# Third layer's focus: dropping the five smallest of each head by a running count of ties, part of it on GpSimd, with the two lanes ordered anew

## What was changed

MAX8 stays. In place of the 64 MATCH_REPLACE8 of a focus and the copy there are operations on whole tiles (128 x 1024). With `limit` the fifth smallest magnitude of a head (negated), GpSimd forms `above = z - limit`: positive where the value is dropped, zero at a tie with the limit, negative where it is kept. VectorE counts how many of the five are equal to the limit, marks the ties, counts them along each head by a scan (`within` is 0 at the first place of a head, so that the count starts anew), and marks what is kept; GpSimd multiplies the mark by the values. So a focus goes VectorE, GpSimd, VectorE, GpSimd, TensorE. Two small memsets of ones on GpSimd are gone. `WEAVE` and `END` are other strings, and the steps of a focus lie otherwise over the pieces.

```diff
...
+GRAIN = 2.0 ** -120
...
-WEAVE = ("fffffsfffsffsffsffssffffsfsffssffsfsfsffsfssfsffsfsffsffsfsfsfssssfssfsfsfffffssfsfsfsfsfsfsfsfsffsf"
...
+WEAVE = ("fffffffssfffsffsfsfsfffffsffssfffssffssfsssffsfsffsffsffsfsfsffssssssfsfssfffffsfssffsfsfsffsfsffsfs"
...
+END = ("fffffsffsffsfffsffssffffsfffssfffssfsfsfsfsffsffffsffffffffsfsfffffffsffffffsfffsffsffffsfsfsfsfsssf"
...
+        within = sb("within", [P, NT * D], BF16)
...
-        def focus_space(ar):
-
-            yin = ar.take(NT * NH * 19).rearrange("p (t h n) -> p t h n", t=NT, h=NH)
-            yout_ = ar.take(NT * NH * 19)
-            yout = yout_.rearrange("p (t h n) -> p t h n", t=NT, h=NH)
+        def focus_space(f, ar):
+            f.above = heads(ar.take(NT * D))
+            fa_ = ar.take(NT * D)
             fb_ = ar.take(NT * D)
-            top8 = fb_[:, 0:NT * NH * 8].rearrange("p (t h n) -> p t h n", t=NT, h=NH)
-            return yin, yout, v3(yout_[:, 0:NT * D], NT), v3(fb_, NT), top8
-
-        yin, yout, fa, fb, top8 = [None, None], [None, None], [None, None], [None, None], [None, None]
+            limit_ = ar.take(NT * NH * 6)
+            f.fa, f.fb, f.z = v3(fa_, NT), v3(fb_, NT), heads(fa_)
+            f.top8 = heads(fb_[:, 0:NT * NH * 8])
+            f.counts, f.count, f.ym = fb_, heads(fb_), heads(fb_)
+            f.same, f.drop = heads(limit_[:, 0:NT * NH * 5]), limit_[:, NT * NH * 5:]
...
+            g.memset(heads(within[:, :])[:, :, 0:1], 0.0).then_inc(setup_step, 1)
+            g.memset(heads(within[:, :])[:, :, 1:DK], 1.0).then_inc(setup_step, 1)
...
+            def over_limit(i, n):
+                f = focuses[i]
+                pool.wait_ge(limit_found[i], n + 1)
+                g.tensor_tensor(f.above, f.z, f.top8[:, :, 4:5].broadcast_to([P, NT * NH, DK]), ALU.subtract).then_inc(over_ready[i], 1)
+                pool.wait_ge(over_ready[i], n + 1)
+            def sparse(i, n):
+                f = focuses[i]
+                pool.wait_ge(kept_marked[i], n + 1)
+                g.tensor_tensor(f.ym, f.above, f.z, ALU.mult).then_inc(sparse_ready[i], 1)
+                pool.wait_ge(sparse_ready[i], n + 1)
...
-                g.memset(yin[0][:, :, :, 16:19], 1.0).then_inc(ones_ready, 1)
...
+                yield "c25"
+                over_limit(0, b)
+                yield "c31"
+                sparse(0, b)
...
-                yield "xt4"
-                got(pool, (b, "xT4", 0))
-                g.memset(yin[h_][:, :, :, 16:19], 1.0).then_inc(q_ones_ready, 1)
-                pool.wait_ge(q_ones_ready, b + 1)
+                focus = before(b, 1, 1)
+                yield "qf8"
+                over_limit(h_, focus)
+                yield "qf11"
+                sparse(h_, focus)
...
-            def focus(i, n, ones_set, ones):
+            def focus(i, n):
+                f = focuses[i]
+                limit = f.top8[:, :, 4:5]
                 dve.wait_ge(log_ready[i], n + 1)
                 link(V.tensor_scalar(fa[i], fa[i], col("focus"), None, ALU.mult))
                 yield
...
                 dve.wait_ge(focus_exp[i], NT * (n + 1))
                 link(V.reciprocal(fco[i], psumm[i]))
                 link(V.tensor_tensor(fco[i], fco[i], fsum[i], ALU.mult))
-                dve.wait_ge(ones_set, ones)
                 yield
                 for t in range(NT):
-                    ins = V.tensor_scalar(yin[i][:, t, :, 0:DK], fb[i][:, t, :].rearrange("p (h n) -> p h n", h=NH),
-                                          fco[i][:, t:t + 1], None, ALU.mult)
+                    ins = V.tensor_scalar(fa[i][:, t, :], fb[i][:, t, :], fco[i][:, t:t + 1], None, ALU.mult)
                     if t == NT - 1:
                         link(ins)
                     yield
-                for t in range(NT):
-                    for h in range(NH):
-                        ins = V.max(top8[i][:, t, h, :], yin[i][:, t, h, 0:DK])
-                        if h % 4 == 3:
-                            if (t, h) == (NT - 1, NH - 1):
-                                link(ins)
-                                link(V.memset(top8[i][:, :, :, 5:8], 1.0))
-                            yield
-                for t in range(NT):
-                    for h in range(NH):
-                        ins = V.match_replace(yout[i][:, t, h, :], top8[i][:, t, h, :], yin[i][:, t, h, :], 0.0)
-                        if h % 4 == 3:
-                            if (t, h) == (NT - 1, NH - 1):
-                                link(ins)
-                            yield
-                V.tensor_copy(ym[i].rearrange("p t (h n) -> p t h n", h=NH), yout[i][:, :, :, 0:DK]).then_inc(sparse_ready[i], 1)
+                for h in range(NT * NH):
+                    ins = V.max(f.top8[:, h, :], f.z[:, h, :])
+                    if h % 4 == 3:
+                        if h == NT * NH - 1:
+                            ins.then_inc(limit_found[i], 1)
+                            dve.wait_ge(limit_found[i], n + 1)
+                        yield
+                link(V.tensor_tensor(f.same, f.top8[:, :, 0:5], limit.broadcast_to([P, NT * NH, 5]), ALU.is_equal))
+                link(V.reduce_sum(f.drop, f.same, AX_X))
+                yield
+                dve.wait_ge(over_ready[i], n + 1)
+                link(V.tensor_scalar(f.count, f.above, 0.0, GRAIN, ALU.is_equal, ALU.mult))
+                link(V.scalar_tensor_tensor(f.count[:, :, 0], f.drop, -GRAIN, f.count[:, :, 0], ALU.mult, ALU.add))
+                link(V.tensor_tensor_scan(f.counts, within[:, :], f.counts, 0.0, ALU.mult, ALU.add))
+                V.tensor_tensor(f.above, f.count, f.above, ALU.is_gt).then_inc(kept_marked[i], 1)
...
-                    if r not in (2, 3):
+                    if r not in (2, 3, 27, 28, 29):
...
-                    for _ in range(1 if f < 3 else 5 if f == 3 else 4 if f < 12 else 1):
+                    for _ in range({3: 5, 4: 4, 5: 4, 6: 4, 7: 4, 9: 0, 11: 0, 12: 0}.get(f, 1)):
...
```

More of the change, by code:

```diff
@@ L141 @@
 SECOND += [f"m{m}" for m in range(6)] + ["y70", "y71"]
-WEAVE = ("fffffsfffsffsffsffssffffsfsffssffsfsfsffsfssfsffsfsffsffsfsfsfssssfssfsfsfffffssfsfsfsfsfsfsfsfsffsf"
[L143 to L149, removed]
+WEAVE = ("fffffffssfffsffsfsfsfffffsffssfffssffssfsssffsfsffsffsffsfsfsffssssssfsfssfffffsfssffsfsfsffsfsffsfs"
+         "fffffsffsffsfsfsfsfffsffsffsfffffsffsffsffffffssfsfsfsfffssfffsfsffsfffsfsfsffsfsfffsffsffsfsfssfsff"
+         "ssfsfffsfsfssfsfsffsfsfsfffssfffsfsfffs")
+END = ("fffffsffsffsfffsffssffffsfffssfffssfsfsfsfsffsffffsffffffffsfsfffffffsffffffsfffsffsffffsfsfsfsfsssf"
+       "sffffffsffffffffffsfffffffffffsfsffffsffffffffffsfffffffffffffsfffsfsfsffsffsfsfsffsfffffffffsfsffss"
+       "fsfsfffffffffsssfsffsfssfsssfffsfffffsffsffsssfffsfsfsfsffsffsffsffsffsfffsfsffffsfffssffffsfffsfsfs"
+       "fsffffffsffssfsfsfffsfffffffffff")
 assert WEAVE.count("f") == len(FIRST) and WEAVE.count("s") == len(SECOND)
@@ L359, in network, with heads @@
         PT1 = v3(ar.take(NT * 256), NT)
-        def focus_space(ar):
-            yin = ar.take(NT * NH * 19).rearrange("p (t h n) -> p t h n", t=NT, h=NH)
-            yout_ = ar.take(NT * NH * 19)
-            yout = yout_.rearrange("p (t h n) -> p t h n", t=NT, h=NH)
+        def focus_space(f, ar):
+            f.above = heads(ar.take(NT * D))
+            fa_ = ar.take(NT * D)
             fb_ = ar.take(NT * D)
-            top8 = fb_[:, 0:NT * NH * 8].rearrange("p (t h n) -> p t h n", t=NT, h=NH)
-            return yin, yout, v3(yout_[:, 0:NT * D], NT), v3(fb_, NT), top8
-        yin, yout, fa, fb, top8 = [None, None], [None, None], [None, None], [None, None], [None, None]
+            limit_ = ar.take(NT * NH * 6)
[3 more added lines that the diff above has]
+            f.same, f.drop = heads(limit_[:, 0:NT * NH * 5]), limit_[:, NT * NH * 5:]
+        def heads(ap):
+            return ap.rearrange("p (h n) -> p h n", h=NT * NH)
+        class Focus:
+            pass
+        focuses = (Focus(), Focus())
         ar = Area(one, ONE)
@@ L373, in network @@
         V2 = ar.take(NT * 2 * 132).rearrange("p (t c n) -> p t c n", t=NT, c=2)
-        yin[0], yout[0], fa[0], fb[0], top8[0] = focus_space(ar)
+        focus_space(focuses[0], ar)
         ar = Area(one, ONE)
@@ L385, in network @@
         ar = Area(two_, TWO)
-        yin[1], yout[1], fa[1], fb[1], top8[1] = focus_space(ar)
+        focus_space(focuses[1], ar)
+        fa, fb = [f.fa for f in focuses], [f.fb for f in focuses]
         ym = fb
@@ L425, in __init__ @@
                 self.hid7 = v3(t[:, 4096:4096 + 6 * S], 6)
-        space = (Space(one, ONE, 0), Space(two_, TWO, 3 * NT * NH * 19 - NT * (NH * 19 - D)))
+        space = (Space(one, ONE, 0), Space(two_, TWO, 3 * NT * D + NT * NH * 6))
         ps = stack.enter_context(nc.psum_tensor("ps", [P, 8, 512], F32))
@@ L473, in network @@
         ones_ready = sem("ones_ready")
-        q_ones_ready = sem("q_ones_ready")
+        limit_found = [sem(f"limit_found{i}") for i in range(2)]
```

(21 more changed lines are left out.)

## The computation

```python
    H = 16; HD = 16; KEEP = 11
    def _focus(x, focusing_factor):
        x = jnp.abs(jnp.where(x >= 0, x, LEAKY_SLOPE * x)) + EPS
        nrm = x.mean(axis=-1, keepdims=True)
        return jax.nn.softmax(jnp.log(x) * focusing_factor, axis=-1) * nrm
    def _topk_sparsify(x):
        c = x.shape[-1]
        flat = x.reshape(-1, c)
        _, idx = jax.lax.top_k(jnp.abs(flat), KEEP)
        ...
        return (flat * mask).reshape(x.shape)
    ...
    q = _focus(q @ Wq.T, focusing_factor)
    k = _focus(k @ Wk.T, focusing_factor)
    qh, kh, vh = (_to_heads(q), _to_heads(k), _to_heads(v))
    qh = _topk_sparsify(qh)
    kh = _topk_sparsify(kh)
    k_mean = kh.mean(axis=1)
    z_inv = jnp.einsum('bnd,bd->bn', qh, k_mean) + EPS
    kv = jnp.einsum('bnc,bnd->bcd', kh / sqrt_l, vh / sqrt_l)
    y = jnp.einsum('bnc,bcd->bnd', qh, kv) / z_inv[..., None]
```

## Where the time went without the edit

| | |
|---|---|
| time, median of 3 (lowest to highest) | 1725.81 us (1722.31 to 1727.75) |
| profiled execution: time, span | 1724.68 us, 1722.9 us |
| TensorE clock granted, mean | 0.923 |
| busy: PE / DVE / ACT / POOL | 1551.7 (90%) / 1101.9 (64%) / 512.8 (30%) / 218.2 us (13%) |
| chain of work that ended last, by engine | PE 73%, DVE 16%, ACT 4%, issue 3%, DMA 3%, POOL 2% |
| the same, DVE lines with the largest shares | two L1893 2%, ps L1952 1%, small L1784 1% |

### Profiler output for the unedited kernel

One profiled execution on the slowest core, in us unless ns is written; L12 is line 12 of the kernel. 1 busy time (PEld: TensorE's weight loads), 2 busy tenths in 40 slices (PEclk: granted clock), 3 DMA queues, 4 the chain that ended last, 5 costly groups with the idle time before them and its releaser, 6 DMA issues.

```text
span 1722.9 us, 25327 instructions
## 1 busy us (share of the span) xinstructions
PE 1551.7 (90%) x8382; PEld 1041.7 (60%) x8382; DVE 1101.9 (64%) x4708; ACT 512.8 (30%) x1126; POOL 218.2 (13%) x339
## 2 busy tenths in 40 slices
PE   7998998889999799798999879888998978898898
PEld 3565555557866556456867546445667756685554
DVE  3655767775567875776466776677667676435552
ACT  2326113223352221323353221323342222222220
POOL 2001002020120211002020110200111020203010
PEclk9999999688999899788999999857899998899999
DMA  9000111035521103005641101100054430662100
GB/s 366 2 21 30 56 52 50 1 103 161 183 85 40 61 16 104 26 1 182 201 132 37 68 28 65 65 1 1 25 183 138 129 107 19 196 205 89 37 31 13
DMA packets 42464, 142.54 MB, mean 83 GB/s; under 512 B 4832, under 2 KB 20192, under 8 KB 39904
## 3 DMA queue, kind: packets, MB, share of 16 engines
q1 hardware_dynamic: 39264, 132.53, 22.8%
q0 software_dynamic: 3072, 8.39, 1.4%
HBM read 123.74 MB, written 17.17 MB: 82 GB/s over the span
## 4 chain that ended last, share of the span: by engine, by line
PE 73%; DVE 16%; ACT 4%; issue 3%; DMA 3%; POOL 2%; SPq 0%; DVEq 0%; POOLq 0%; ACTq 0%
PE ps L562 41%; PE ps L716 4%; PE ps L650 3%; PE ps L739 3%; PE ps L568 2%; PE ps L665 2%; PE ps L863 2%; PE ps L699 2%; DVE two L1893 2%; ACT one L1569 2%; PE ps L577 2%; PE ps L646 1%; PE ps L935 1%; DVE ps L1952 1%; DVE small L1784 1%
## 5 line engine op out<-in xcount | busy, mean ns | idle before, releaser
L562 PE MATMUL ps<-xnT,ring 128*128 128x512 f32 x544 | 252.0, 612 | 3.3 <-DVE two L1834 1.2
L1569 ACT ACTIVATE one<-ps,small 128x288 f32<-128x288 f32 (+2 forms) x256 | 104.9, 459 | 244.4 <-DVE small L1952 244.3
L562 PEld LDWEIGHTS ps<-xnT,ring 128*128 128x128 f32 x544 | 104.0, 195 | 121.6 <-issue 114.4
L562 PE MATMUL ps<-ring,two 128*128 128x256 f32 x516 | 130.4, 398 | 10.5 <-DVE two L2350 8.0
L1952 DVE CUSTOM_DVE_ANT_0 ps<-ps,constb 128x288 f32<-128x288 f32 (+2 forms) x256 | 99.5, 430 | 49.5 <-PE ps L650 36.5
L562 PE MATMUL ps<-two,ring 128*128 128x128 f32 (+1 forms) x768 | 113.3, 302 | 6.7 <-DVE two L2284 6.4
L1367 POOL TENSOR_SCALAR small<-small 128x4 f32<-128x4 f32 x44 | 12.9, 293 | 833.8 <-DVE small L1787 833.8
L562 PEld LDWEIGHTS ps<-ring,two 128*128 128x128 f32 x516 | 98.2, 199 | 30.6 <-DVE two L2350 9.7
L863 PEld LDWEIGHTS ps<-small,onesk 128*128 128x128 f32 x384 | 64.8, 191 | 76.8 <-DVE small L2033 53.4
L1977 DVE COPY one<-ps 128x512 f32<-128x512 f32 (+1 forms) x144 | 85.6, 595 | 39.5 <-PE ps L665 34.3
L650 PE MATMUL ps<-one 32*128 32x288 f32 (+1 forms) x384 | 76.0, 476 | 37.1 <-ACT one L1569 25.6
(11 more groups left out here) (354 smaller groups left out, 2958.0 us busy)
## 6 DMA issues: line engine op xcount, KB each, us to landing
ring<-in_experts SPq DMA_DIRECT2D x60, 768.0 KB, 4.5
ring<-in_first SPq DMA_DIRECT2D x16, 1024.0 KB, 4.7
ring<-in_first SPq DMA_DIRECT2D x12, 768.0 KB, 4.3
ring<-in_wint SPq DMA_DIRECT2D x12, 768.0 KB, 4.2
ring<-in_second SPq DMA_DIRECT2D x8, 768.0 KB, 4.6
two<-slots_in SPq DMA_DIRECT2D x9, 640.0 KB, 6.0
slots_out<-two SPq DMA_DIRECT2D x45, 128.0 KB, 4.4
ring<-in_second SPq DMA_DIRECT2D x8, 512.0 KB, 3.8
```

Of the source, the lines that this page charges most:

```text
L562: ins = T.matmul(out_, lhs(k), rhs(k), start=start and k == ks[0], stop=stop and k == ks[-1])
L1569: taken(A(probs[:, slot_of(u), j, 0:WIN[qt]], psb((b, "S", u, j))[:, 0:WIN[qt]], ACT.Exp, bias=nm[:, u % 2, j:j + 1], scale=-1.0), (b, "S" ...
```

## On the chip

Change in run time: +1.2%.

The changed kernel takes 1743.08 us (median of 6, 1736.66 to 1747.62) against 1726.66 us for the kernel before: a ratio of 1.0119, 95% interval 1.0089 to 1.0148. It is slower, where the prediction had 1708 us. Measured a second time on another chip the ratio is 1.0152 (1.0105 to 1.0200).

What follows compares the result with a forecast made beforehand. It took TensorE, busy 90%, to head the chain, with VectorE holding 16%. Of some 40 us of removed work on the path, two thirds (27 us) less a third for waits left 18 us: 1708 us, range 1690 to 1726 us.

Steps and rivals of the forecast that it cites:

- 80 us freed: VectorE, all eight focuses: gives up about 10 of 14.7 us a focus, two thirds, or 80 us.
- 40 us on the path: Replacements on the chain that ended last: some 30 us in the queries' focuses in `two`, 9.5 us in the last focus.
- the 18 us of the forecast: Whole kernel: two thirds of 40 us is 27 us, less a third for waits, leaves 18 us won.
- VectorE would give up 117.6 us: VectorE: the 512 removed replacements and their value loads sum to 117.6 us, or 14.7 us a focus.
- the new operations take about 4.8 us a focus: VectorE: three passes over a 1024-element tile at 1.22 us each and three small operations, about 4.8 us a focus.
- The other 30 us: Queries' focuses in `two`: the removed line holds about 2% of the span, some 30 us, on the chain.
- the last focus would win 5 us: Last focus, nothing beside it: 14.7 us become 4.8 + 4.7 us and four handovers, some 5 us won.
- a third of the gain, 9 us: Taken back from 27 us for waits on GpSimd and new limits in the new order, mainly TensorE's own queue.
- GpSimd's passes cost latency alone: GpSimd, 13% busy: two added tensor_tensor passes of 2.36 us each cost only latency.
- they would hold the queries' focuses: Way to slower: handovers to GpSimd hold VectorE and TensorE over 5 us in each queries' focus; chance of slower 0.15.
- the new order would lose elsewhere: Other half of the way to slower: the new order loses elsewhere what the old had fitted; chance of slower 0.15.
- the warned-of loss (to 1735 us): Whole kernel: GpSimd handovers holding the queries' focuses plus the new order's losses end near 1735 us; chance of slower 0.15.

## Afterwards

### Why the prediction was wrong

The changed kernel is slower by 1.2% (1743.08 against 1726.66 us) where 1708 us was forecast. The main cause: the new focus brings its last operations to VectorE in two undivided pieces, the tie marks with their sum (2.6 us) and the count, scan and mark (4.5 us), in the middle of the first layer's coordinate descent, whose rounds go back and forth between VectorE and TensorE in about 0.9 us. Two rounds of every batch become about 2.9 and 4.8 us long, TensorE waits for the row sum with which VectorE begins a round, and in the first batch it then ran 11.2 us at the lower of its two clock levels (granted 0.51). Of the 2.6 us, 1.6 are a wait of VectorE for GpSimd's subtraction (the tie marks took 2.11 us, 0.49 without it). With the old order kept, the new focus cost 2.0%; the same focus with these pieces begun after the subtraction and dealt out over the rounds, mostly 256 elements at a time, cost 0.2% (interval -0.06 to 0.48%). TensorE's wait for the row sums was 13.4 us before, 31.1 us with the pieces whole and 13.5 us with them dealt out, both in the old order. How much of this is the size of the pieces and how much the wait for GpSimd, no run separates.

The second cause is the new order. Given to the old focus it cost 1.8%, with new waits of TensorE in the two middle stages (those in which one batch is in the first lane and the batch before it in the second), among them 4.1 us and 4.0 us at two sets of transposes in one stage. With the new focus it gives a part back: the changed kernel waits 20.5 us for the row sums, not 31.1 us, and its last stage is shorter than before (8.9 and, in a second profile, 5.4 us), but the two middle stages stay 7.5 and 10.3 us longer (7.9 and 7.1 in the second). With the pieces dealt out under the new order the kernel was still 0.7% slower. The costs do not add: 2.0% and 1.8% alone, 1.2 and 1.5% in two measurements together. In the profiles either one alone made the middle stages 8 to 12 us longer each, and only without both did these return to their old length.

The step that failed twice over: the prediction took work off VectorE as time won, at 80 us freed and 40 us on the path, where 33 and about 22 us were measured, and it put at nothing what the new operations would cost inside the coordinate descent, where they made the main loss. Even with the pieces dealt out and the old order kept, the new focus won nothing, so the 18 us of the forecast were not there in that form either.

Step by step:

- That VectorE would give up 117.6 us was mis-sized: it adds up the loads and the replacements, 163 and 83 ns, which overlap. One head took 149 ns (64 heads in 9.54 us), so 512 of them 76 us. The prediction itself quotes the last focus at 9.5 us and yet prices a focus at 14.7.
- That the new operations take about 4.8 us a focus was too low: 6.4 us. The scan took 2.29 us for 1024 elements, where 1.22 us had been set, and the tie marks 2.11 us where GpSimd's subtraction had begun first, 0.49 us where VectorE did.
- So VectorE's busy time fell by 33 us, not 80. This was the first failed term.
- That some 40 us of the removed work lay on the path was wrong by half: without the replacements at all the kernel gained 1.3% (interval 0.7 to 1.8%), about 22 us. TensorE's wait at the last focus, 13.5 us before and 3.9 us then, gives 9.6 us of it. The other 30 us, read off the chain as the queries' focuses of the first three batches, were mostly not there: the two middle stages hold two of these three focuses and in the profiles took 815.9 us together without the replacements, 816.6 us with them. Where a line stands on the chain, another wait can take its place when it goes. The replacements in the coordinate descent came four to a round, in time in which VectorE would have waited for TensorE: without them VectorE waited 66.2 us there in place of 49.7, and TensorE's wait for the row sums stayed at 12.1 us.
- That the last focus would win 5 us was wrong for the same reasons: 9.5 us from GpSimd's subtraction to TensorE, against 10.3 us from the first replacement. TensorE's wait there went from 13.5 to 12.4 us.
- That a third of the gain, 9 us, covers the waits on GpSimd and the new order was too little: the new order alone cost the old focus 1.8%, about 31 us.
- That GpSimd's passes cost latency alone was not quite so: its subtraction held up VectorE's tie marks by 1.6 us in each focus of the keys. That they would hold the queries' focuses, as the way to a slower kernel, did not show: with the pieces of the keys dealt out and the old order kept, the queries' focuses kept both passes, and the kernel was at most 0.5% slower. That the new order would lose elsewhere, the other half of that warning, came true. The size of the warned-of loss (to 1735 us) was near, but by luck in the main, since its main mechanism was another: the prediction asked how much work VectorE has, and not in what pieces it comes between two dependent steps of another piece of work.

What stays open: which single places of the new order cost the middle stages their time, and how the two causes share it there. The time of the kernel with the pieces dealt out and only the middle stages' order set back scattered over 1.9%. Open too is why the new focus won nothing even with its pieces dealt out and the old order, though VectorE was then busy 28.5 us less; the granted clock of those runs was 0.917 to 0.926, that of the kernel before beside them 0.925 to 0.935.

### What to carry to other kernels

Work tucked into the gaps of a latency chain cost little here as long as its pieces were no longer than the gap, so before it is replaced by fewer and larger operations, read the gap and cut the new ones to it. A busy sum of overlapping instructions is no saving; take the time from one start to the next. Nor is a share of the chain that ended last: leave the work out once and measure. When a change comes with a new order, measure each with the other's old version: here each half alone lost about as much as both together, so neither could be judged from the whole.

### What was not expected of the hardware

- A tensor_tensor on VectorE and one on GpSimd kept each other out. The tie marks took 0.49 us alone; begun 0.24 us behind GpSimd's subtraction (175.94 to 177.94 us) they ended 0.35 us behind its end, after 2.11 us. In the last focus VectorE began 0.05 us ahead: 0.49 us there, and GpSimd's subtraction took 2.30 in place of 2.00 us. The Trainium skill says so, in "SBUF — State Buffer", section "SBUF: two separate sides": the two engines share a pair of ports under an exclusive lock, held for the whole instruction by whichever starts first, also where the VectorE operation has two SBUF inputs and the GpSimd operation reads SBUF. The trace agrees. The reduce behind them, which reads one tile, ran beside the subtraction there and kept its 0.49 us.
- The scan took 2.24 ns an element (2291 ns for 1024), a tensor_tensor of the same size 1.20 ns (1225 ns).
- In the first batch of the changed kernel a wait of 2.01 and one of 3.40 us of TensorE stood ahead of 11.2 us at a granted clock of 0.51, the lower of its two levels; in a second profile of it these 11.2 us had 0.50. In the same rounds of the kernel before TensorE was busy for all of 6.90 us, and the clock stayed at 1.00.
